# Four graph layers on one core: three waits reordered at the start and in the third layer, and the first input fetched between strips 0 and 1

### Which function is being tuned?

```python
h = relu(layernorm(x)); x = x + L0(h, h0, a, temp, adj)      # masked softmax, two products U @ .
h = relu(layernorm(x)); x = x + L1(h, adj, ...)              # adj @ (tanh(h W + b) W')
h = relu(layernorm(x)); x = x + L2(h, x2, adj, ...)          # below
h = relu(layernorm(x)); x = x + L3(h, input2, adj, a1, a2)   # masked softmax over adj, @ input2

def L2(x1, x2, G1, G2, ...):                                 # G1 = G2 = adj
    def conv(x, a, eps, W, b):
        ax = a @ x
        h = ax + (1.0 + eps[0]) * ax
        for i in range(3):
            h = relu(h @ W[i].T + b[i])
        return h
    return concatenate((conv(x1, ...), conv(x2, ...)), axis=1) @ Wm.T + bm

def scores_of_L0(h, a):                                      # e is masked by adj, then softmax
    return leaky_relu(h @ a[:128] + (h @ a[128:]).T)
```

### What does the change do?

The maxima of y and x2 over the partitions are found by a transpose on TensorE, a reduction on VectorE and a matmul with a row of ones, no longer by GpSimd. TensorE transposes the pieces of strip 0 one pair of pairs ahead of its matmuls. The load of x is issued behind the rows of strip 0, not of strip 1. F1 is transposed at the start of strip 3, not of strip 2. In stage 2 ScalarE copies the sums of strip s before it does the relu of strip s-1.

```diff
-F1_STRIP = 2
+F1_STRIP = 3
...
-                    if (s, q) == (1, 15):
+                    if (s, q) == (0, 15):
                         ld(by_strip(PX), two_rows(x), "x_in")
...
+            g.did(pool.memset(ROW1, 1.0))
...
-            for k in range(2):
-                pool.wait_ge(sm("ranges_made"), k + 1)
-                pool.partition_all_reduce(COL[:, AMY + k:AMY + k + 1], SM[:, 3 + k:4 + k], 128, bass.bass_isa.ReduceOp.max)\
-                    .then_inc(sm("ranges_all"), 1)
...
-            dve.wait_ge(sm("ranges_all"), 1)
+            def range_all(k):
+                dve.wait_ge(sm("range_t"), k + 1)
+                red(SM[0:1, 6 + k:7 + k], ps[6][0:1, 0:D], AX.X, ALU.max).then_inc(sm("ranges_top"), 1)
+                dve.wait_ge(sm("ranges_all"), k + 1)
+                v.do(dve.tensor_copy(col(AMY + k), ps[7][:, 0:1]))
+
+            range_all(0)
             scales(AMY, SY).then_inc(sm("scales_made"), 1)
...
-            dve.wait_ge(sm("ranges_all"), 2)
+            range_all(1)
             scales(AMX, SX).then_inc(sm("scales_made"), 1)
...
-            def nets(s):
-
+            def sums(s):
                 act.wait_ge(sm("prod_2"), s + 1)
                 A(NETS[:, 0, 0:SW], ps[BANK_2[s % 2]][:, 0:SW], ACT.Copy).then_inc(sm("net_sb0"), 1)
+
+            def nets(s):
                 for l in range(3):
...
             for s in range(S):
+                sums(s)
+                if s > 0:
+                    hidden(s - 1)
                 nets(s)
-                if s < S - 1:
-                    hidden(s)
...
+                def range_over(k):
+                    pe.wait_ge(sm("ranges_made"), k + 1)
+                    pe.transpose(ps[6][0:1, 0:D], SM[:, 3 + k:4 + k], IDF[:]).then_inc(sm("range_t"), 1)
+                    pe.wait_ge(sm("ranges_top"), k + 1)
+                    pe.matmul(ps[7][:, 0:1], ROW1[0:1, :], SM[0:1, 6 + k:7 + k], start=True, stop=True).then_inc(sm("ranges_all"), 1)
...
-                        transpose_pair(0, c8)
-                        transpose_pair(0, c8 + 1)
+                        if c8 == 0:
+                            transpose_pair(0, 0)
+                            transpose_pair(0, 1)
+                            range_over(0)
+                        if c8 < 6:
+                            transpose_pair(0, c8 + 2)
+                            transpose_pair(0, c8 + 3)
+                        if c8 == 4:
+                            range_over(1)
```

More of the change, by code:

```diff
@@ L90 @@
 y_in x2_in0 x2_in1 xin0 xin1 x_in vec_in a3_in w_in rows_in0 rows_in1 rows_in2 rows_in3 rows_in4 rows_in5 rows_in6 rows_in7 rows_used at_ready consts_made
-ranges_made ranges_all scales_made rx_high rxx_high rx_ready rxx_ready var_made rstd_made h_made f1_done f1_ps f1t_made scores_made
+ranges_made range_t ranges_top ranges_all scales_made rx_high rxx_high rx_ready rxx_ready var_made rstd_made h_made f1_done f1_ps f1t_made scores_made
 maxima_made maxima_all exps_wanted exps_made coefs_made ra_made r3_made ha_ready f1_stored ra_stored r3_stored
@@ L226, in build @@
         BG, BM, A1R, ONES = (ROWS[:, k, :] for k in range(4))
+        ROW1 = ST16[0:1, 1, :].bitcast(F32)[:, 0:D]
         FT = ST16[0:T].rearrange("p i c -> p (i c)").bitcast(F32)[:, 0:D]
```

### What does the profiler show before the change?

How to read it: one execution, slowest core, us unless ns; L and a number is a source line. 1 busy time by engine, 2 the same in 40 slices (tenths; PEclk the granted TensorE clock), 3 DMA queues, 4 the chain that set the end, 5 groups by cost and what they waited for, 6 DMA issues and landing times. The chain is left out here.

```text
span 1404.1 us, 28691 instructions
## 1 busy us (share of the span) xinstructions
PE 1295.5 (92%) x11753; PEld 1135.7 (81%) x11753; DVE 912.9 (65%) x2925; ACT 494.9 (35%) x845; POOL 80.5 (6%) x108
## 2 busy tenths in 40 slices
PE   2759899999999999999999999998788989999996
PEld 2649789999888888888888888886677778788885
DVE  4598998893666666444454435443876777978774
ACT  3525345553232323267767752112232231000000
POOL 1220001000000000010010001110000000000000
PEclk9979999999999999999999999999999999999998
DMA  7938889885111100211111131120011000211110
GB/s 247 301 120 262 267 299 331 272 256 179 31 43 35 39 16 24 86 46 31 31 46 31 31 111 42 39 102 25 24 34 35 26 25 16 61 31 46 32 42 18
DMA packets 85751, 131.06 MB, mean 93 GB/s; under 512 B 9344, under 2 KB 47392, under 8 KB 84592
## 3 DMA queue, kind: packets, MB, share of 16 engines
q1 hardware_dynamic: 83280, 120.24, 26.3%
q0 software_dynamic: 2336, 8.94, 2.2%
HBM read 105.85 MB, written 23.30 MB: 92 GB/s over the span
## 5 line engine op out<-in xcount | busy, mean ns | idle before, releaser
L1636 PE MATMUL ps<-RR,GH 128*128 128x264 f16 (+1 forms) x3072 | 688.8, 275 | 5.5 <-DVE GH L1043 3.3
L1636 PE MATMUL ps<-RR,AT 128*128 128x264 f16 (+1 forms) x3072 | 688.7, 275 | 0.0
L1636 PEld LDWEIGHTS ps<-RR,GH 128*128 128x128 fp8e4 x3072 | 300.9, 98 | 49.4 <-issue 4.7
L1636 PEld LDWEIGHTS ps<-RR,AT 128*128 128x128 fp8e4 x3072 | 300.9, 98 | 43.9
L1355 ACT ACTIVATE AT<-ps 128x1024 uint8<-128x1024 bf16 x128 | 130.6, 1024 | 177.9 <-PE ps L1573 177.9
L689 DVE TENSOR_SCALAR STG<-F1R,F2N 128x256 uint8<-128x256 f32 x640 | 174.8, 347 | 0.0
L1430 ACT ACTIVATE EV<-ps 128x264 f32<-128x264 f32 x128 | 42.6, 384 | 281.5 <-PE ps L1636 249.1
L1612 PE MATMUL ps<-RR,AT 128*128 128x256 f16 x1024 | 127.7, 278 | 15.1 <-DVE RR L597 9.4
L1465 ACT ACTIVATE AT<-AT,COL 128x2048 fp8e4<-128x2048 uint8 x64 | 126.0, 1993 | 13.3 <-PE ps L1636 13.3
L1791 PE MATMUL ps<-AT,RR 128*128 128x256 fp8e4 x1024 | 126.6, 276 | 0.1
L1617 PE MATMUL ps<-AT,RR 128*128 128x256 fp8e4 x1024 | 124.9, 274 | 0.0
(11 more groups left out here) (226 smaller groups left out, 1192.7 us busy)
## 6 DMA issues: line engine op xcount, KB each, us to landing
STG<-in_adj_dram SPq DMA_DIRECT2D x128, 256.0 KB, 4.4
BUF<-in_adj_dram SPq DMA_DIRECT2D x128, 256.0 KB, 3.9
r_s<-AT POOLq DMA_DIRECT2D x8, 528.0 KB, 5.2
RR<-r_s SPq DMA_DIRECT2D x2, 2112.0 KB, 7.8
ax_s<-EV SPq DMA_DIRECT2D x16, 256.0 KB, 3.9
BUF<-in_x_dram SPq DMA_DIRECT2D x32, 128.0 KB, 2.3
ra_s<-AT POOLq DMA_DIRECT2D x1, 2112.0 KB, 10.2
RR<-ra_s SPq DMA_DIRECT2D x2, 1056.0 KB, 5.3
```

Of the source, the lines that this page charges most:

```text
L1636: ins = pe.matmul(ps[banks[it][g]][:, 0:width], left(s, jb, it) if g else GHf[:, s % 2, o:o + D], right[jb // 16][:, jb % 16, g * width:(g ...
```

### How long did it take before?

| what | value |
|---|---|
| time, median of 3 runs | 1408.9 us (1405.25 to 1409.06) |
| profiled execution: its time / its span | 1406.22 us / 1404.1 us |
| TensorE busy, of the span | 1295.5 us, 92% |
| VectorE busy | 912.9 us, 65% |
| ScalarE busy | 494.9 us, 35% |
| mean granted clock of TensorE | 0.983 |
| TensorE gets F1 for its transpose | at 93.35 us, after 15.5 us of waiting |
| TensorE begins strip 5 | at 152.36 us, after 2.83 us for VectorE's combine |

### What did the forecast say?

TensorE, 92% busy, was taken to set the end. 18 us from the third layer's stage and 10 us from the start sum to 28 us: 1408.9 - 28 = 1381 us, range 1367 to 1395.

### Faster or slower?

New time over old: 0.9829, so faster.

The changed kernel takes 1384.14 us (median of 4 runs, 1383.2 to 1386.05), against 1407.86 us for the kernel before in the same comparison: a ratio of 0.9829, 95% interval 0.9805 to 0.9853, or 23.7 us less. The profiled executions have spans of 1404.1 and 1382.7 us, 21.4 us apart.

The account below looks back on a forecast made before the run.

Parts of the forecast that it names:

- the third layer's stage: TensorE's waits for ScalarE's copy of the sums: 25 us removed, less 4 and 3 us of other waits, 18 us gained.
- the start: Stretch up to strip 5: input and statistics come some 19 us earlier, of which 10 us stay as gain.
- longer waits for VectorE's copy of the F1 row: Third layer, first two strips, where VectorE codes four chunks and this copy is late already: 4 us lost.
- new waits for the relus: Third layer: new short waits of TensorE behind ScalarE's relus, 3 us lost.
- the input's statistics on VectorE: Start: with the input loaded ahead of strip 1's rows, they begin near 38 us instead of 57.91.
- F1's transpose: Start: at strip 3 it waits for strip 2 on TensorE; mask coding begins only about 10 us before 111.40.
- waits of 6 to 8 us before strips 4 and 5: Start: TensorE was to stand 6 to 8 us before these two strips.
- VectorE's splits: Start: a transpose, reduction and matmul of about 3 us bring them some 4 us forward, ending near 38 us.
- F1's way through DRAM: Start, behind the transpose of F1: still takes about 8 us.

### Why the prediction came out right

The forecast was 1381 us, 28 us less: 18 us from the third layer's stage and 10 us from the start. The measured gain is 23.7 us, to 1384.14 us, and most of it has one cause. Both parts gave less than forecast, 16.1 and 5.9 us in the profile, by the mechanisms that were named; no two large errors cancelled.

- **The main cause is ScalarE's order in the third layer's stage.** Before, ScalarE did the relu of the previous strip, which waits for VectorE's statistics, and only then the copy of this strip's sums, for which TensorE was standing: 25.4 us in 15 waits. With this order changed alone the kernel took 1390.5 us instead of 1407.46, ratio 0.9883 (0.9866 to 0.9901), so 17.0 us of the whole change's 23.7 are this. The stage itself lost 15.3 us with this order alone and 16.1 in the full change. The forecast of the stage was 25 us removed, less 4 us of longer waits for VectorE's copy of the F1 row and 3 us of new waits for the relus. It holds in kind, and one term was too small: 25.1 us are removed in the stage, 6.2 come back as waits for that copy, 3.1 as waits for the relus, and 15.8 are left. The page Perfetto Trace Analysis of the Trainium skill, under "Per-engine timelines", calls ScalarE's execution "strict FIFO"; the trace agrees, the ready sums stood behind a relu that was not ready.

- **The return of those waits was in the right place.** The forecast put the longer waits in the first two strips that VectorE codes. Both waits for the F1 row fall in strips where VectorE codes four chunks instead of two; they were 2.60 and 2.16 us and are 5.80 and 5.17 us. In the later strips no such wait is left, and most of the gain stays: a strip goes from 12.82 us before (1022.84 to 1035.66 between two of the waits for the sums, 1.58 us each) to 11.43 (F1 row copied at 1043.41 and at 1054.84), 1.39 us less.

- **The start keeps little of its lead, for the reason forecast, but less than forecast: 6 us, not 10.** The forecast let the input's statistics on VectorE begin near 38 us, some 19 us sooner, and gave 9 of these back, because F1's transpose now waits for strip 2. The statistics do begin 17.3 us sooner (40.60 instead of 57.91). F1's transpose, moved to the start of strip 3, takes most of that back, and the mask coding begins 5.8 us sooner: VectorE is ready for it at 86.16 us and stands 10.51 us until TensorE has ended strip 2 at 96.36. With the transpose put back to strip 2 and the rest of the change kept, the kernel took 1374.76 us, the mask coding began at 93.98 instead of 105.57 us and strip 5 at 134.57 instead of 146.15. So this part of the change costs some 9 us by the medians, 11.6 by the profiled spans (1382.7 against 1371.1). It saves TensorE nothing to speak of: strip 2 has to wait for VectorE's first combine, which ends right behind F1. The forecast's waits of 6 to 8 us before strips 4 and 5 measured 7.17 and 4.11 us; one of 7.56 us before strip 2 was not in it.

- **Three terms of the start were mis-sized.** The first: VectorE's splits (of y and x2 into two f16 parts each) were to end near 38 us, 4 us earlier, with the largest values found by a transpose, a reduction and a matmul in about 3 us; they end at 40.51, 1.4 us earlier than 41.92. For y the new way does take 2.85 us from the end of VectorE's reduction to the use of the result (13.65 to 16.50), where GpSimd's took 7.84 (13.55 to 21.39). For x2 GpSimd was done 0.88 us after VectorE (31.33 to 32.21), but the new transpose stands in TensorE's order behind half of strip 0 and starts 4.44 us after VectorE is ready (26.44 to 30.88); VectorE stands 2.82 us for it. VectorE's lead over the kernel before, 4.89 us until then, shrinks to 1.05 us (32.13 instead of 33.18). The second: the forecast had no slow clock in it. F1's transpose waits for strip 2, and that strip takes 19.99 us (76.37 to 96.36, to the first transpose behind it), where strip 3 at full clock takes 17.11 (97.21 to 114.32). Strip 2 ran slow in the kernel before as well (19.43, 94.39 to 113.82), but there F1's transpose stood ahead of it. The third: F1's way through DRAM took 8.90 us (96.67 to 105.57), and the forecast had 8. It gave no length for strip 2, so how the missing 4 us divide among these cannot be said.

- **The early input is what makes the start gain at all.** With the load put back behind strip 1's rows and the rest kept, the kernel took 1400.38 us, and its first stage ended 6.3 us later than before the change. The early load alone on the old kernel took 1395.28 us, ratio 0.9926 (0.99 to 0.9952).

What stays open is how the rest of the start divides. With F1 at strip 2 the first stage ends at 330.2 us in the changed kernel and at 336.2 in the old one with the early load; the reductions on TensorE and the transposes one step ahead, which together let x go out at 24.44 instead of 30.43 us, were not tried one by one.

### What carries over to other kernels?

On an engine that works in order, put the step that another engine stands waiting for ahead of a step that itself waits for a third engine; the waits' releasers name both. When an input comes earlier, follow its whole chain through every engine: a hand-over moved to a later strip on one engine can take back more than the transfer gave, and the timeline of the waiting engine shows it as a new wait with the other engine's name. Before a small reduction is moved to TensorE, look at where it lands in TensorE's order: the first gained 4.9 us by it, the second lost 3.8 of them again.

### What did the runs show of the hardware?

A stand of some 7 us costs TensorE more than the stand. In the changed kernel it idles 7.56 us before strip 2, 7.17 before strip 4 and 4.11 before strip 5. Busy time of the engines in stretches around these (columns as named; PEclk is the granted clock):

```profile
core 0: us, PE busy (x) PEld busy (x) DVE busy (x) ACT busy (x) POOL busy (x), PEclk, DMA share, GB/s
72.00:76.00 4.00, 0.00 (x0) 0.00 (x0) 3.99 (x1) 0.00 (x0) 0.00 (x0) 0.51 0.01 2
76.00:80.00 4.00, 3.63 (x19) 2.66 (x20) 3.98 (x3) 0.00 (x0) 0.00 (x0) 0.50 0.41 131
80.00:84.00 4.00, 4.00 (x36) 3.40 (x35) 3.97 (x2) 1.45 (x3) 0.00 (x0) 0.71 0.44 131
84.00:96.00 12.00, 12.00 (x132) 11.05 (x130) 2.10 (x7) 6.33 (x8) 0.39 (x1) 1.00 0.73 223
...
122.00:126.00 4.00, 3.91 (x21) 2.85 (x22) 3.93 (x5) 0.00 (x0) 0.00 (x0) 0.50 0.39 131
```

The clock is at 0.50, the lower of its two levels (1.2 GHz), while TensorE idles before strip 2 and in its first stretch of work afterwards, and returns to 1.00 (2.4 GHz) as it goes on working; 16 matmuls that take 1.91 us at the full clock take 3.60. Counted from the first matmul to the first transpose of the next strip's pieces, strip 2 takes 19.99 us and strip 4 19.34 (122.09 to 141.43), against 17.11 for strip 3 between them: they lose 2.9 and 2.2 us in this way.

The loss does not grow with the stand. TensorE's rows behind five stands, three of the changed kernel and two of it with the load of x put back (start, us busy, the stand in brackets):

```profile
76.37 3.60 PE L1630 MATMUL ps<-RR,AT 128*128 128x256 f16 x16 [7.56 <-DVE EV L657]
122.09 3.59 PE L1630 MATMUL ps<-RR,AT 128*128 128x256 f16 x16 [7.17 <-DVE EV L657]
146.15 2.65 PE L1630 MATMUL ps<-RR,AT 128*128 128x256 f16 x16 [4.11 <-DVE EV L657]
...
90.62 3.25 PE L1630 MATMUL ps<-RR,AT 128*128 128x256 f16 x16 [15.05 <-DVE EV L657]
159.51 3.60 PE L1630 MATMUL ps<-RR,AT 128*128 128x256 f16 x16 [3.58 <-DVE EV L657]
```

Behind the stand of 3.58 us the granted clock is 0.50 from 159.5 to 163.5 us, and the 16 matmuls take as long as behind 7.56; behind 15.05 us the strip takes 18.44 us (90.62 to 109.06), a loss of only 1.3. With F1's transpose at strip 2, TensorE waits 2.72 us before strip 5, and the 16 matmuls behind that wait take 1.92 us, at the full clock; the kernel before, after 2.83 us at the same place, shows the same 1.92. The page TensorE: Matmul & The Clock Gate of the Trainium skill, in Part 1, says that the default state is throttled and activity releases the throttle; these rows agree.
